# DLRM forward on one core: a new split of the six on-chip tables into spans, lookup vectors placed in halves, reductions moved beside dense work, and the relus on ScalarE

**Profile.** How to read it: one execution, slowest core, us unless ns; L and a number is a source line. 1 busy time by engine, 2 the same in 40 slices (tenths; PEclk the granted TensorE clock), 3 DMA queues, 4 the chain that set the end, 5 groups by cost and what they waited for, 6 DMA issues and landing times.

```text
span 1739.3 us, 34689 instructions
## 1 busy us (share of the span) xinstructions
PE 1396.8 (80%) x13592; PEld 1071.5 (62%) x13592; DVE 1175.7 (68%) x2259; ACT 993.1 (57%) x1900; POOL 1276.2 (73%) x1353
## 2 busy tenths in 40 slices
PE   3567668898888988888897878787878788888965
PEld 1333346676766767666675767675757676666764
DVE  6677777778687676867766564656565656677644
ACT  3455555747557475665746574656465655657422
POOL 7777777777777777777777777777776767677772
PEclk9777879999999999999998998898989898999976
DMA  6766766554244334334334323324444434455310
GB/s 174 269 221 223 240 231 208 195 180 139 83 138 139 91 130 128 104 128 139 120 101 131 90 82 94 127 83 138 139 139 134 138 129 142 136 194 181 96 27 9
DMA packets 69115, 243.17 MB, mean 140 GB/s; under 512 B 26735, under 2 KB 37759, under 8 KB 59598
## 3 DMA queue, kind: packets, MB, share of 16 engines
q1 hardware_dynamic: 23620, 167.20, 26.4%
q0 software_dynamic: 43008, 44.13, 12.7%
q10 hardware_dynamic: 2326, 29.64, 4.1%
HBM read 211.95 MB, written 28.91 MB: 138 GB/s over the span
## 4 chain that ended last, share of the span: by engine, by line
PE 41%; ACT 20%; DVE 16%; POOL 9%; issue 9%; DMA 4%; SPq 0%; ACTq 0%; POOLq 0%; DVEq 0%
PE kept_ps L684 18%; POOL fetched L345 9%; ACT counts L365 9%; ACT z L427 9%; PE count_ps L666 6%; DVE counts L488 6%; PE work_ps L768 5%; DMA vec<-in_kept_rows 4%; PE work_ps L753 4%; DVE vec L540 2%; DVE sums L496 2%; DVE vec L502 2%; PE work_ps L798 1%; PE work_ps L776 1%; DVE table L507 1%
## 5 line engine op out<-in xcount | busy, mean ns | idle before, releaser
L345 POOL DMA_INDIRECT fetched<-in_emb,row_ids x1344 | 1274.7, 948 | 430.6 <-issue 406.1
L365 ACT ACTIVATE counts<-count_ps 128x784 bf16<-128x784 f32 (+1 forms) x640 | 581.7, 909 | 551.5 <-PE count_ps L666 540.1
L684 PE MATMUL kept_ps<-table,counts 128*128 128x192 bf16 x7840 | 813.1, 258 | 6.4 <-DVE table L507 5.2
L684 PEld LDWEIGHTS kept_ps<-table,counts 128*128 128x128 bf16 x7840 | 657.5, 102 | 137.1 <-issue 131.0
L488 DVE CAST counts<-count_ps 128x784 bf16<-128x784 f32 (+1 forms) x640 | 555.1, 867 | 228.8 <-PE count_ps L666 205.7
L666 PE MATMUL count_ps<-code_mask,lo_mask 32*128 32x392 bf16 x2560 | 237.2, 350 | 120.5 <-DVE counts L488 90.1
L427 ACT ACTIVATE z<-work_ps 32x56 f32<-32x56 f32 x896 | 230.3, 257 | 12.9
L666 PEld LDWEIGHTS count_ps<-code_mask,lo_mask 32*128 32x128 bf16 x2560 | 77.8, 91 | 244.7 <-issue 219.3
L480 DVE TENSOR_SCALAR code_mask<-ramp,kept_code 128x392 bf16<-128x392 f16 x640 | 216.5, 339 | 0.0
L496 DVE TENSOR_REDUCE sums<-fetched 128x128 f32<-128x512 f32 x168 | 171.2, 1026 | 3.7 <-DMA fetched<-in_emb,row_ids 3.6
L753 PE MATMUL work_ps<-vec 64*128 64x112 f32 x896 | 73.2, 310 | 63.4 <-ACT z L427 63.4
(11 more groups left out here) (62 smaller groups left out, 607.1 us busy)
## 6 DMA issues: line engine op xcount, KB each, us to landing
table<-split_rows SPq DMA_DIRECT2D x60, 2352.0 KB
split_rows<-table ACTq DMA_DIRECT2D x12, 2352.0 KB, 9.2
fetched<-in_emb,row_ids POOLq DMA_INDIRECT x1344
vec<-in_kept_rows SPq DMA_DIRECT2D x84, 224.0 KB, 3.1
tw0z_sb<-in_tw0z SPq DMA_DIRECT2D x1, 1792.0 KB
row_ids<-in_sparse_idx SPq DMA_DIRECT2D x1, 660.0 KB, 9.6
bw_sb<-in_bw ACTq DMA_DIRECT2D x1, 512.0 KB
tw_sb<-in_tw SPq DMA_DIRECT2D x1, 512.0 KB
```

The costliest lines, as they stand in the source:

```text
L345: pool.indirect_dma_start(out=fetched[:, n % FETCH_RING, t, l, :], out_offset=None, in_=emb_rows, in_offset=bass.IndirectOffsetOnAxis(ap=r ...
L365: act.activation(counts_to(v, 0, act_banks(v)), counts_from(0, act_banks(v)), ACT.Copy).then_inc(low_copied, 1)
L684: last = pe.matmul(kept_out(at), counts[:, i % 2, c, :], table[:, k % 2, c, :], start=(at % 2 == 0 and h == 0 and c == 0), stop=(h == 1 an ...
```

**Timings so far.**

| | before |
|---|---|
| median of three runs | 1742.5 us |
| profiled execution, its own time | 1741.1 us |
| its span | 1739.3 us |
| mean granted TensorE clock | 0.918 |
| busy: TensorE matmul / VectorE / ScalarE / GpSimd | 1396.8 / 1175.7 / 993.1 / 1276.2 us |
| first 270 us: TensorE / VectorE busy, clock | 168.18 / 194.04 us, 0.82 |
| 500 to 900 us: TensorE / VectorE busy, clock | 344.95 / 290.14 us, 0.97 |
| 900 to 1300 us: TensorE / VectorE busy, clock | 329.11 / 247.14 us, 0.91 |
| 1650 to 1739 us: TensorE / VectorE busy, clock | 53.42 / 42.32 us, 0.73 |

**Computes.**

```python
# B = 2048 samples, 13 dense features, 26 tables of 12500 rows x 64, 4 lookups per table; all f32
for W, b in bot:                          # 13 -> 512 -> 256 -> 64
    x = relu(x @ W.T + b)
E = vmap(lambda tab, ix: tab[ix].sum(axis=1))(emb_tables, sparse_idx)    # (B, 26, 64)
Tcat = concatenate([x[:, None, :], E], axis=1)                           # (B, 27, 64)
Z = einsum('bim,bjm->bij', Tcat, Tcat)
R = concatenate([x, Z[:, lower triangle]], axis=1)                       # (B, 415)
for W, b in top:                          # 415 -> 512 -> 256 -> 1
    R = relu(R @ W.T + b)                 # sigmoid in the last layer
```

**Change tried.** The spans become 2, 3, 3, 3, 3 and 2 groups with 6, 6, 4, 6, 6 and 6 kept tables. The sum of groups times kept tables goes from 80 to 90: 180 steps or 720 units instead of 160 steps or 640 units, and 163 fetched pairs instead of 168. The prologue does 96 units instead of 48. The groups behind it have 72, 72, 32, 32, 32, six times 48, three times 32 and twice no units; before they had 64, five times 48, six times 32, twice 48 and twice none.

SHARES puts more of a group's units into the four Gram stages (36 of 54 instead of 8 of 16). The lookup vectors of even tables come first in `vec` and those of odd tables behind them, so that each copy writes vectors that lie next to one another; the two halves of such a copy are dealt out between units. SUMS_AT limits how many pairs VectorE sums at each stage, five of them at the first layer of the top net. ScalarE does the relus and the bottom net's x. The four count banks are always copied two by ScalarE and two by VectorE. The weights of the first top layer are put in the new order of the vectors on the host, as they were laid out there before.

```diff
--- before.py
+++ after.py
@@ -17,7 +17,7 @@
 CHUNKS = 98
 HALF = CHUNKS // 2
 EIGHT = 8
-SPANS = ((1, 6), (2, 4), (3, 4), (3, 6), (3, 4), (2, 6), (2, 6))
+SPANS = ((2, 6), (3, 6), (3, 4), (3, 6), (3, 6), (2, 6))
 MASK_RING = 8
 AHEAD = 5
 FETCH_RING = 8
@@ -25,10 +25,11 @@
 PIECES = 3
 PART = 7
 RAW_RING = 4
-SHARES = (1, 1, 2, 2, 2, 2, 1, 1, 1, 1, 1, 1)
+SHARES = (3, 3, 9, 9, 9, 9, 2, 2, 2, 2, 2, 2)
+SUMS_AT = (1, 0, 1, 1, 1, 1, 5, 1, 0, 1, 1, 0)
 STAGES = len(SHARES)
 ACT_SAMPLES, DVE_SAMPLES = (0, 1, 2, 3), ()
-US_HEAD, US_PAIR, US_SPLIT, US_STEP, US_DENSE, US_MARGIN = 6.0, 10.1, 18.0, 6.4, 30.0, 14.0
+US_HEAD, US_PAIR, US_SPLIT, US_STEP, US_DENSE, US_MARGIN = 6.0, 10.1, 24.0, 6.4, 30.0, 14.0
 
 
 def dlrm_kernel(nc, dense, sparse_idx, kept_idx, emb, kept_rows, bw0, bb0, bw1, bb1, bw2, bb2, tw0x, tw0z, tb0, tw1, tb1,
@@ -106,7 +107,6 @@
             part = done * sum(SHARES) + sum(SHARES[:stage + 1])
             units_before.append(sum(span_units[:s + 1]) + span_units[s + 1] * part // (size * sum(SHARES)))
     assert units_before[-1] == units and HALF % PART == 0
-    last_of_stage = {end - 1 + blocks for begin, end in zip(units_before, units_before[1:]) if end > begin}
     first_halves = 2 * MOST_KEPT
     units_per_half = blocks * SPANS[0][0]
     parts = HALF // PART
@@ -114,14 +114,15 @@
     def units_after_stage(g, stage):
         return units_before[g * STAGES + stage + 1]
 
-    def z_shares(g, turn, samples, other):
-        if span_of[g] == len(spans) - 1:
-            samples = samples[:2] or other[:2]
-        copies = [(r, q) for r in samples for q in range(4)]
-        begin, end = units_before[g * STAGES + 2 + turn], units_after_stage(g, 2 + turn)
+    def z_samples(g, samples, other):
+        samples = samples if span_of[g] < len(spans) - 1 else samples[:2] or other[:2]
+        return [(r, q) for r in samples for q in range(4)]
+
+    def spread(g, stage, work):
+        begin, end = units_before[g * STAGES + stage], units_after_stage(g, stage)
         parts = max(1, end - begin)
         for n in range(parts):
-            yield range(begin + n, min(begin + n + 1, end)), copies[len(copies) * n // parts:len(copies) * (n + 1) // parts]
+            yield range(begin + n, min(begin + n + 1, end)), work[len(work) * n // parts:len(work) * (n + 1) // parts]
 
     landed_at_stage = []
     at = US_HEAD + 2 * US_PAIR + US_SPLIT * first_halves
@@ -130,7 +131,8 @@
         for stage in range(STAGES):
             landed = int((at - US_HEAD - US_MARGIN) / US_PAIR)
             needed = fetch_end[g] - (tables - kept_of[span_of[g]]) // 2 + len(octets[0]) if stage == 0 else fetch_end[g]
-            landed_at_stage.append(min(max(landed, needed), len(fetches)))
+            before = landed_at_stage[-1] if landed_at_stage else int((at - US_HEAD - US_MARGIN) / US_PAIR)
+            landed_at_stage.append(min(max(min(landed, before + SUMS_AT[stage]), needed, before), len(fetches)))
             at += US_DENSE / STAGES
             at += US_STEP / blocks * (units_before[g * STAGES + stage + 1] - units_before[g * STAGES + stage])
 
@@ -267,9 +269,6 @@
         def counts_from(begin, end):
             return count_ps[:, begin:end, 0:mask_columns].rearrange("p q (c b) -> p q c b", b=EIGHT)
 
-        def act_banks(v):
-            return 3 if v in last_of_stage else 2
-
         def kept_out(at):
             return kept_ps[:, at // 2, at % 2 * PIECES * dim:(at % 2 + 1) * PIECES * dim]
 
@@ -362,7 +361,7 @@
                 act.wait_ge(counted, v + 1)
                 if r == 0 and i >= 2:
                     act.wait_ge(multiplied, i - 1)
-                act.activation(counts_to(v, 0, act_banks(v)), counts_from(0, act_banks(v)),
+                act.activation(counts_to(v, 0, 2), counts_from(0, 2),
                                ACT.Copy).then_inc(low_copied, 1)
 
             def make_high(b):
@@ -411,21 +410,53 @@
 
             def place_low(g, n):
                 octet = octets[n]
-                at = slice(1 + 2 * octet[0], 1 + 2 * octet[-1] + 1, 2)
+                at = slice(1 + octet[0], 1 + octet[-1] + 1)
                 act.wait_ge(turned, 2 * g + n + 1)
-                for half in range(2):
-                    last = act.activation(vec[half * dim:(half + 1) * dim, :, at].rearrange("p b k -> p k b"),
-                                          work_ps[0:dim, 0:len(octet), half * dim:(half + 1) * dim], ACT.Copy)
-                last.then_inc(placed_low, 1)
+                for unit_range, halves in spread(g, n, (0, 1)):
+                    for half in halves:
+                        last = act.activation(vec[half * dim:(half + 1) * dim, :, at],
+                                              work_ps[0:dim, 0:len(octet), half * dim:(half + 1) * dim].rearrange("p k b -> p b k"),
+                                              ACT.Copy)
+                    if 1 in halves:
+                        last.then_inc(placed_low, 1)
+                    kept_units(unit_range.start, unit_range.stop)
 
             def copy_z(g, turn):
-                for n, (unit_range, copies) in enumerate(z_shares(g, turn, ACT_SAMPLES, DVE_SAMPLES)):
+                for n, (unit_range, copies) in enumerate(spread(g, 2 + turn, z_samples(g, ACT_SAMPLES, DVE_SAMPLES))):
                     kept_units(unit_range.start, unit_range.stop)
                     if n == 0:
                         act.wait_ge(z_done, turns * g + turn + 1)
                     for r, q in copies:
                         last = act.activation(z_to(turn, r, q), z_from(z_bank(g, turn), r, q), ACT.Copy)
                 last.then_inc(z_copied_act, 1)
+
+            def relu_top1(g):
+                act.wait_ge(top1_done, g + 1)
+                act.activation(th1[:, :, :], work_ps[:, 0:4, :], ACT.Relu).then_inc(top1_relu, 1)
+
+            def relu_top2(g):
+                act.wait_ge(top2_done, g + 1)
+                for m in range(kt2):
+                    last = act.activation(th2[:, m, :], work_ps[:, 4 + m, :], ACT.Relu, bias=tb1_sb[:, m:m + 1])
+                last.then_inc(top2_relu, 1)
+
+            def relu_bottom1(g):
+                act.wait_ge(bot1_done, g + 1)
+                act.activation(bh1[:, :, :], work_ps[:, 0:4, :], ACT.Relu).then_inc(bot1_relu, 1)
+
+            def relu_bottom2(g):
+                act.wait_ge(bot2_done, g + 1)
+                for m in range(kb2):
+                    last = act.activation(bh2[:, m, :], work_ps[:, 4 + m, :], ACT.Relu, bias=bb1_sb[:, m:m + 1])
+                last.then_inc(bot2_relu, 1)
+
+            def make_x(g):
+                act.wait_ge(bot3_done, g + 1)
+                act.activation(x_sb[0:dim, :], work_ps[0:dim, 6, :], ACT.Relu, bias=bb2_sb[:, 0:1])
+                for half in range(2):
+                    last = act.activation(vec[half * dim:(half + 1) * dim, :, 0],
+                                          work_ps[0:dim, 6, half * dim:(half + 1) * dim], ACT.Relu, bias=bb2_sb[:, 0:1])
+                last.then_inc(x_ready, 1)
 
             def finish(g):
                 act.wait_ge(top3_done, g + 1)
@@ -446,21 +477,29 @@
                     store_half(k)
                 if k + 1 < first_halves:
                     split_parts(k + 1, parts * r // units_per_half, parts * (r + 1) // units_per_half)
+            act.wait_ge(bot_loaded, 16 * 7)
+            relu_bottom1(0)
+            relu_bottom2(0)
+            make_x(0)
             act.wait_ge(top_loaded, 16 * 7)
             for g in range(groups):
                 place_low(g, 0)
-                after_stage(g, 0)
                 place_low(g, 1)
-                after_stage(g, 1)
                 for turn in range(turns):
                     copy_z(g, turn)
+                relu_top1(g)
                 after_stage(g, 6)
+                relu_top2(g)
                 after_stage(g, 7)
                 finish(g)
                 after_stage(g, 8)
-                after_stage(g, 9)
-                after_stage(g, 10)
-                after_stage(g, 11)
+                if g + 1 < groups:
+                    relu_bottom1(g + 1)
+                    after_stage(g, 9)
+                    relu_bottom2(g + 1)
+                    after_stage(g, 10)
+                    make_x(g + 1)
+                    after_stage(g, 11)
 
         @block.vector
         def _(dve):
@@ -485,7 +524,7 @@
                 dve.wait_ge(counted, v + 1)
                 if r == 0 and i >= 2:
                     dve.wait_ge(multiplied, i - 1)
-                dve.tensor_copy(counts_to(v, act_banks(v), 4), counts_from(act_banks(v), 4)).then_inc(high_copied, 1)
+                dve.tensor_copy(counts_to(v, 2, 4), counts_from(2, 4)).then_inc(high_copied, 1)
 
             def sum_lookups(begin, end):
                 for n in range(begin, end):
@@ -534,15 +573,18 @@
 
             def place_high(g, n):
                 octet = octets[n]
-                at = slice(2 + 2 * octet[0], 2 + 2 * octet[-1] + 1, 2)
```

(56 more changed lines are left out.)

**After the run.** The edit cost 1.1% of the run time.

The changed kernel takes 1763.05 us, the median of four runs (1760.72 to 1763.31), beside 1742.93 us for the kernel before on the same chip: the ratio is 1.0113, with a 95% interval of 1.0095 to 1.013. It is slower by about 20 us, where 1702 us, some 40 us less than before, were forecast.

The account below looks back on a forecast made before the run. Gathers and TensorE were taken as nearly level bounds: five fewer pairs give 1692 us, TensorE finds about 150 us in waits and clock to end about level, and later sums add 5 to 10 us: 1702 us, range 1682 to 1745.

Parts of the forecast that it names:

- The gathers as a floor: GpSimd gathers without a break and the last gather, at 1707 us with some 33 us behind it, sets the end.
- the five pairs: On GpSimd, five fewer fetched pairs at 10.0 us each take 50 us off the end: 1742.5 to 1692 us.
- The added units: On TensorE, 80 more units add 131 us of matmuls; growth of some 60 us in the prologue, some 60 after.
- What the waits and the clock would give back: On TensorE, three quarters of waits for count and z copies go, about 125 us, plus some 30 us from the clock.
- The sums: Later sums on VectorE may hold the gather ring for another 5 to 10 us.
- The other side that was named: ScalarE and prologue VectorE keep waits half alive, 85 us return, TensorE ends about 1760 us; slower by over 0.2%: chance 0.13.

**Why the prediction was wrong.**

**The main cause.** The changed kernel is slower because VectorE, which works through a fixed list, comes to sums whose gathers have not landed yet, 32 times and for 114.5 us (3.6 us before), and TensorE stands behind it for want of count copies. With the sums placed later by two constants of the timetable, and nothing else altered, the kernel took 1690.4 us instead of 1763.1, and 1743.2 for the kernel before. With the timetable untouched and the data made to land earlier (one gather of eight left out) it took 1676.1 us. The second kernel also issues fewer gathers; the first doesn't, and it carries the 73 us. So the change with a timetable that fits it is worth 53 us to the good, and the unadapted timetable turns it into 20 us to the bad. The kernel before was not run with the later timetable; it waited 3.6 us for gathers and 23.4 us for the ring, so there is little there for later sums to win, but that is argued.

**How the timetable came to be wrong.** Two things in the change moved it against the kernel. The prologue was reckoned 72 us longer (12 halves at 24 us instead of 18) and grew by 40 us really, which used up the 29 us by which the kernel before lagged behind its timetable at the first group. And the rest of the change made the groups shorter, while the timetable still reckoned 6.4 us a step and 30 us of dense work: without waits for gathers, in the run with later sums, a group with 48 units took 97.6 us and one with 32 units 75.2 us, where the timetable says 106.8 and 81.2 and the kernel before took 104.3 and 87.8. In the changed kernel as it stands the 48-unit groups took 105.2 us. The timetable asks for a pair every 10.1 us of its reckoning, so for 106.8 / 10.1 = 10.6 pairs in such a group, and at 10.0 us a pair these take GpSimd 106 us (an estimate from these numbers, near what was measured): the kernel was held to the pace of the gathers. Reckoning the prologue 36 us shorter, which moves every sum later by that much, gained nothing (1764.3 us): the ring of eight pairs ran full early, GpSimd stood 45.4 us for it, and the later gathers landed later by about that much.

**The gathers as a floor: the five pairs were priced rightly, but the wrong end was read from them.** I took 50 us off the end because GpSimd gathered without a break and its last gather set the end. It had stood 23.4 us for the ring, 21.6 us of that in five waits between 1321 and 1488 us, and gathers were 9% of the chain that ended last: the last gather was itself made late by sums of VectorE's list. In the changed kernel the last one is issued 72 us earlier (1634.5 instead of 1706.7 us: five pairs, and 23 us of waits for the ring that are gone). But 122 us of work stand behind its landing instead of 30, since VectorE's list asks for the pair in group 13 and it is needed in group 15.

**The added units: oversized.** I allowed 60 us for the prologue and 60 us for the rest. In the old code with the new spans alone the whole came to 70 us instead of 120, 38 of it in the prologue; the 80 units fill waits as well as add work, and some 16 us of waits for the last gathers at the end fell away with them (the last two groups took 68.7 us instead of 84.4).

**What the waits and the clock would give back: the clock was about right, the waits were oversized, and both were hidden.** I expected about 125 us from shorter waits and some 30 us from the clock, 155 us. From the old code with the new spans to the new code with later sums it is 1813.2 - 1690.4 = 123 us. Between the profiled executions of these two, TensorE's time without work (span less busy) fell from 320 to 237 us, by 83 us, and its busy time for the same number of matmuls from 1487.5 to 1448.3 us, by 39 us, with the granted clock up from 0.947 to 0.973. The waits for z copies went from 80.8 to 39.7 us and those for VectorE's count copies from 102.9 to 44.3 us. I had also put a stretch at half clock behind each wait. The trace of the kernel before doesn't bear that out: of 41 waits for z copies in front of sixteen Gram matmuls (255 to 1650 us), 30 were followed by matmuls that took 1.15 to 1.21 us together and 11 by matmuls that took 1.78 to 2.05 us. A placing copy on VectorE fell from 889 to 594 ns with the contiguous order, and on ScalarE from 900 to 548 ns. How much of the 123 us belongs to the contiguous order, the shares, the relus on ScalarE or the two-by-two copies was not taken apart. The units priced 50 us too high and the gains priced 32 us too high work against each other, so that 1690 us with fitting sums comes near the forecast of 1702 us is in part luck.

**The sums: the step that failed.** The only term for the sums was that later ones might hold the gather ring for 5 to 10 us; a wait of VectorE for a gather had no term, so it stood at nothing. That looks at one side of the timetable only. In the changed kernel GpSimd waited 0.3 us for sums, and VectorE 114.5 us for gathers, which cost 73 us: the sums were too early, not too late. The profile before had the warning: VectorE waited for a gather only once in it, so the distance was kept by the kernel's lag behind a fixed timetable, and I was forecasting a kernel that would be relieved of some 150 us of waits on the compute side with the same constants of step and dense work.

**The other side that was named.** 1760 us was given as the strongest way to the slow side, and the time came out there, but for another reason. It was to be ScalarE, loaded with relus, and VectorE in the prologue. In the trace of the changed kernel TensorE waits 5.6 us in all for ScalarE's relus and 2.4 us for its x, and the prologue grew by 40 us, less than I had allowed. That the number fits is chance.

**Read with the Trainium skill.** "Perfetto Trace Analysis", section Sequencer Loop, says that an engine instruction once queued waits there for its semaphores. The trace of the changed kernel agrees: the sum at 1016.9 us waited 3.95 us, and the count copy behind it, whose input TensorE had finished before 1014 us, began only at 1017.9 us. The same page, section Optimization Strategy, advises to find the gaps of the engine that should be busy and what would end them; here one step back is not enough, as TensorE's gap is put down to VectorE's count copy, and only VectorE's own idle time names the gather.

**To carry to other kernels.**

Where an in-order engine consumes prefetched data by a timetable fixed at build time, the timetable is part of the kernel's speed: whoever makes the work between the consumptions faster must have the timetable reckon it shorter too, so that fewer consumptions stand in each stage; if not, the gain can be handed back as waits for data that nobody needs yet. Lay the reckoned time of each stage beside the real one in the trace; a consumption may be as late as the ring allows and no earlier than the landing, and a wait on the producer on one side or on the consumer on the other says which bound is hit. When a change moves the end by less than its parts, look at how much work stands behind the last transfer: 122 us instead of 30 us showed here that the transfer was waited for two groups too soon.

**What the runs showed of the hardware.**

A wait of a few microseconds can cost TensorE more than its own length. In the changed kernel, behind a wait of 4.06 us, four count matmuls took 0.52 us instead of 0.35 and the next 13 table matmuls 2.26 us instead of 1.25 at the full clock (a ratio of 1.8, near the step between TensorE's two levels, 2.4 and 1.2 GHz). Not every wait did this: behind one of 2.15 us at 1356.5 us four count matmuls took 0.35 us as usual. Over 300 to 900 us the granted clock was 0.97 in the changed kernel and 0.98 with later sums, from 900 to 1300 us 0.96 and 0.99. "TensorE: Matmul & The Clock Gate" of the Trainium skill, section What's actually happening, has the clock passing half or all of its pulses by how busy the engine has been; the two speeds in these rows agree.

The rate of the gathers was the same in all kernels, apart from waits for the ring: 1.25 us from one to the next, 10.0 us for the eight of a pair and about 8.8 us where a pair had seven.
